# W1 stored in DRAM in the order in which the FFN's loads take it, in a pre-norm attention and FFN layer

### What is the reference?

```python
def attn(x, W_qkv, W_out):            # x 8 x 2048 x 1024, W_qkv 16 x 1024 x 192, W_out 16 x 64 x 1024
    qkv = jnp.einsum('bsd,ndh->bnsh', x, W_qkv)
    q, k, v = jnp.split(qkv, 3, axis=-1)
    attn = jnp.einsum('bnqh,bnkh->bnqk', q, k) * scale
    attn = jax.nn.softmax(attn + mask, axis=-1)          # causal
    out = jnp.einsum('bnqk,bnkh->bnqh', attn, v)
    out = out.reshape(B, -1, S)
    return jnp.einsum('bds,nhd->bsd', out, W_out)
def ffn(x, w1, b1, w2, b2):           # w1 1024 x 4096, w2 4096 x 1024
    h = jax.nn.relu(jnp.einsum('bsd,dw->bsw', x, w1) + b1)
    return jnp.einsum('bsw,wd->bsd', h, w2) + b2
x = x + attn(layernorm(x), W_qkv, W_out)
x = x + ffn(layernorm(x), w1, b1, w2, b2)
```

### Which lines change?

The host hands W1 over as 8 blocks of 512 columns, each 128 partitions by 8 x 512 elements, which is the layout of w1b. Each of the kernel's W1 copies becomes one consecutive piece: 128 rows of 1024 elements for a whole copy (before, 256 rows of 512 elements), 32 rows of 1024 for a quarter (before, 64 of 512). The number, size and order of the copies and the elements that they cover together stay, as do the loads of w1b. A quarter now covers other elements of its block than before.

```diff
-    w1_d = nc.dram_tensor("w1", [D, W1N], F32, kind="ExternalInput")
+    w1_d = nc.dram_tensor("w1", [8, 128, DC * 512], F32, kind="ExternalInput")
...
             def cast(i):
-                k, q = divmod(i, 4)
                 e.dma_start(
-                    AP(w1b_d, k * 128 * DC * 512 + 1024 * q,
-                       [[DC * 512, 128], [512, 2], [1, 512]]),
-                    AP(w1_d, 512 * k + 256 * q * W1N,
-                       [[W1N, 128], [128 * W1N, 2], [1, 512]]),
+                    AP(w1b_d, i * 128 * 1024, [[1024, 128], [1, 1024]]),
+                    AP(w1_d, i * 128 * 1024, [[1024, 128], [1, 1024]]),
                 ).then_inc(w1_cast, 16)
             def cast_quarter(i):
                 e.wait_ge(pe_s, CAST0 + i - 4 * EARLY + 1)
                 if i < 128:
-                    k, dc, r = i // 16, i % 16 // 2, 64 * (i % 2)
                     e.dma_start(
-                        AP(w1b_d, (k * 128 + r) * DC * 512 + dc * 512, [[DC * 512, 64], [1, 512]]),
-                        AP(w1_d, 512 * k + (128 * dc + r) * W1N, [[W1N, 64], [1, 512]]),
+                        AP(w1b_d, i * 32 * 1024, [[1024, 32], [1, 1024]]),
+                        AP(w1_d, i * 32 * 1024, [[1024, 32], [1, 1024]]),
                     ).then_inc(w1_cast, 16)
...
-    w1 = np.ascontiguousarray(np.asarray(L0_ffn_w1, dtype=np.float32))
+    w1 = np.ascontiguousarray(
+        np.asarray(L0_ffn_w1, dtype=np.float32).reshape(DC, 128, 8, 512).transpose(2, 1, 0, 3)
+    ).reshape(8, 128, DC * 512)
```

### Where does the old version spend its time?

How to read it: one execution, slowest core, us unless ns; L and a number is a source line. 1 busy time by engine, 2 the same in 40 slices (tenths; PEclk the granted TensorE clock), 3 DMA queues, 4 the chain that set the end, 5 groups by cost and what they waited for, 6 DMA issues and landing times.

```text
span 859.2 us, 22045 instructions; the slowest of 8 cores (848.6 to 859.2 us)
## 1 busy us (share of the span) xinstructions
PE 804.0 (94%) x9808; PEld 419.8 (49%) x9808; DVE 306.2 (36%) x493; ACT 325.6 (38%) x420; POOL 155.2 (18%) x245
## 2 busy tenths in 40 slices
PE   2999989989899998996999999999999999999998
PEld 1445455655456564664444444444444444444443
DVE  4750234333334433543653006530046410244200
ACT  3563578978799898894010000100000100000000
POOL 0133000445455553003140000400002200000000
PEclk9999999999999999996999999999999999999999
DMA  8999921577666665017734112441114320144010
GB/s 272 294 147 126 118 56 28 47 93 70 91 78 75 80 77 103 4 52 245 249 145 147 37 49 90 146 143 64 37 72 149 143 78 37 37 148 146 13 49 37
DMA packets 32990, 87.53 MB, mean 102 GB/s; under 512 B 6272, under 2 KB 15616, under 8 KB 27904
## 3 DMA queue, kind: packets, MB, share of 16 engines
q0 software_dynamic: 20224, 24.24, 23.2%
q1 hardware_dynamic: 12672, 61.89, 20.6%
HBM read 101.42 MB, written 25.17 MB: 147 GB/s over the span
## 4 chain that ended last, share of the span: by engine, by line
PE 86%; DMA 4%; issue 3%; ACT 2%; DVE 2%; DVEq 1%; SPq 0%; ACTq 0%
PE arena L670 26%; PE arena L646 24%; PE arena L455 10%; PE arena L548 9%; PE arena L512 7%; PE arena L411 4%; DMA x_sb<-x 2%; DMA wstage<-w1b 2%; ACT p_sb L751 2%; PE arena L432 1%; PE arena L567 1%; PE arenab L389 1%; DVE obf_sb L815 1%; PE arena L524 1%; PE arena L488 1%
## 5 line engine op out<-in xcount | busy, mean ns | idle before, releaser
L751 ACT ACTIVATE p_sb<-arena 128x1024 bf16<-128x1024 f32 (+1 forms) x320 | 261.7, 920 | 33.9 <-PE arena L512 18.0
L646 PE MATMUL arena<-lnf_sb,wstage 128*128 128x512 bf16 x1024 | 225.9, 381 | 4.0 <-DMA wstage<-w1b 2.6
L646 PEld LDWEIGHTS arena<-lnf_sb,wstage 128*128 128x128 bf16 x1024 | 99.9, 98 | 123.9 <-issue 7.6
L455 PE MATMUL arena<-lnf_sb,wstage 64*128 64x512 bf16 x896 | 132.5, 381 | 3.3 <-issue 3.3
L894 DVE TENSOR_SCALAR h_sb<-arena,b1c_sb 128x512 bf16<-128x512 f32 x128 | 95.6, 747 | 109.2 <-PE arena L646 108.4
L548 PE MATMUL arena<-v_all,p_sb 64*128 64x65 bf16 x4352 | 113.1, 191 | 9.4 <-issue 5.3
L512 PE MATMUL arena<-qpair,kpair 64*128 64x512 bf16 (+3 forms) x640 | 113.8, 351 | 4.6 <-ACT p_sb L751 3.8
L670 PE MATMUL arena<-lnf_sb,h_sb 128*128 128x512 bf16 x512 | 115.7, 379 | 0.0
L670 PE MATMUL arena<-w2hi_sb,h_sb 128*128 128x512 bf16 x512 | 115.7, 379 | 0.0
L548 PEld LDWEIGHTS arena<-v_all,p_sb 64*128 64x128 bf16 x4352 | 88.7, 95 | 39.3 <-PE arena L548 14.6
L908 DVE TENSOR_TENSOR x_sb<-arena,x_sb 128x512 f32<-128x512 f32 x32 | 22.1, 692 | 198.6 <-PE arena L670 198.6
(11 more groups left out here) (50 smaller groups left out, 431.9 us busy)
## 6 DMA issues: line engine op xcount, KB each, us to landing
wstage<-w1b SPq DMA_DIRECT2D x32, 1024.0 KB, 4.8
x_sb<-x SPq DMA_DIRECT2D x16, 512.0 KB, 20.3
w2b<-w POOLq DMA_DIRECT2D x128, 64.0 KB, 2.7
y<-x_sb SPq DMA_DIRECT2D x32, 256.0 KB, 2.0
w1b<-w POOLq DMA_DIRECT2D x16, 256.0 KB, 24.0
w1b<-w POOLq DMA_DIRECT2D x64, 64.0 KB, 4.0
lnf_sb<-w2b SPq DMA_DIRECT2D x2, 2048.0 KB, 13.9
w2hi_sb<-w2b SPq DMA_DIRECT2D x2, 2048.0 KB, 23.1
```

The source lines that it names most:

```text
L455: mm = e.matmul(bankap(6 + isk), AP(wstage, r * 8192 + ((pair - 1) % 4) * 2048 + dc * 256 + isk * 128, [[8 * 1024, 64], [1, 128]]), lnf_sb ...
L646: mm = e.matmul(bankap(ww % 4, TF), AP(wstage, 4 * ((n // 4) % 2) * 1024 + dc * 512 + (ww % 4) * 128, [[8 * 1024, 128], [1, 128]]), lnf2_s ...
L751: at(e.activation(AP(p_sb, (n % NP) * 1024, [[NP * 1024, 128], [512, 2], [1, w]]), AP(arena, 2 * (n % 2) * 512 + off, [[AR, 128], [512, 2] ...
```

### How fast was the old version?

| what | us |
|---|---|
| time, median of 3 (lowest to highest) | 862.14 (861.87 to 863.17) |
| the profiled execution's own time | 860.7 |
| its span on the slowest core (all cores) | 859.2 (848.6 to 859.2) |
| PE busy | 804.0 (94%) |
| ACT busy | 325.6 (38%) |
| DVE busy | 306.2 (36%) |
| GpSimd's DMA queue, packets and MB | 20224, 24.24 MB, 23.2% of 16 engines' span |
| issue, in the chain that ended last | 3% |
| mean granted TensorE clock, slowest core | 0.986 |

### What was expected?

TensorE was taken to bound the kernel. About 1 us from the first stop, 0.3 from its clock and 0.3 from later stops gave 862.1 - 1.6 = 860.5, rounded to 860.6 us; range 857.6 to 863.3.

### What happened to the run time?

Run time stayed within half a per cent, down by 0.47%.

The changed kernel took 860.16 us (median of 20 runs), the kernel before beside it 865.51 us (20 runs). The ratio is 0.9953, 95% interval 0.9937 to 0.9969: faster by 0.5%. The profiled executions hardly show the gain (860.75 us after, 860.7 before): they come from scattered distributions, and the one of before lies at the fast end of its own. The mean of the eight cores' spans parts the two kernels more cleanly: 856.3 us over 37 executions of the kernel before, 852.2 us over 16 of the changed one; the profiled executions have 854.0 and 852.9.

The account below looks back on a forecast made before the run.

Parts of the forecast that it names:

- TensorE's stops for issue: Attention stage: TensorE halts 3.15, 2.34, 1.24, 1.23 and 2.21 us up to 226 us, inferred to be code late behind transfers.
- nothing waits for the copies themselves: W1 copies: medians to landing, 4.0 against 2.7 us, are latency nobody waits for; copies can only crowd the DMA engines.
- the longer row saves a tenth of the engines' time: W1 quarters: 9.8 engine-us each should near W2's 8.8; DMA share lower by 0.07 from 156 to 217 us.
- the first stop: Attention stage, the 3.15 us halt for issue: may lose about 1 us, and its lowered clock 0.3 us.
- a saturated stretch that ends 4 us sooner: Up to 110 us: a tenth of the 16 whole copies, about 64 engine-us, is 4 us of the stretch.
- the later stops: Attention stage, TensorE's halts for issue after the first, up to 226 us: lose about 0.3 us together.
- The strong case for slower: Sooner transfers let wqk rows and casts meet other fetches; two more 1.2 us stops with a clock drop: 864.5 us; slower 0.09.

### Why was the prediction right, and which term was too small?

The main cause of the gain: W1's 64 quarter copies, issued one a score step from 155 to 216 us, move the same bytes in 32 rows of 1024 elements instead of 64 rows of 512 and so hold the DMA engines less (share 0.80 to 0.65, mean of the cores); TensorE's code then arrives less late and TensorE stops less, 3.9 us a core instead of 6.4 from 130 to 232 us. With the quarters alone changed the kernel took 0.9963 of the time before (0.9925 to 1.0001), with the whole copies alone 1.0008 (0.9977 to 1.0039); with quarters of 128 rows of 256 elements it was slower, 1.0074 (1.0047 to 1.0101). The stops go the same way, 9.7 us a core with those rows of 256. Whether the engines' time or the number of rows and packets delays the code was not parted: they rise together.

- The prediction took TensorE's stops for issue to be code that arrives late behind transfers, and called it an inference. This held: 35 of 40 stops end 1.15 to 1.65 us after a 16 KB packet of the instruction queue, against a tenth of random moments, and TensorE has run some 155 instructions further when such a packet starts than when another does.
- It said that nothing waits for the copies themselves, so that their shorter landing is worth nothing directly. This fits: a quarter landed after 3.1 instead of 4.0 us, no wait for a W1 copy stands on any core's chain from 150 to 330 us, and the gain that the traces show is in the stops and their clock.
- It said that the longer row saves a tenth of the engines' time, by the rate of W2's copies, 8.8 engine-us against 9.8, and forecast a share lower by 0.07. That was half of what came: 0.80 to 0.65, mean of the cores, and 11.5 to 9.6 engine-us a quarter with the wqk loads in it. The core on which it was worked out is one of the two lowest with 0.75, and W2's rows have the right length but are not laid end to end in the bf16 copy; with quarters of such separate rows the share was 0.72, with consecutive ones 0.65. The second half of the fall bought no time that can be told (0.9961 against 0.9953).
- It gave the first stop, at 107 us, a gain of 1.3 us with its clock, through a saturated stretch that ends 4 us sooner. This failed. The mean stop there was 2.46 us before and 2.9 to 3.3 us in the changed kernel and in four others with other forms of the quarters or of the whole copies, also in the one where the whole copies were as before (3.15). The share from 100 to 110 us fell from 1.05 to 0.92, but from 110 to 120 us it rose from 0.32 to 0.49 (means of the cores), and the whole copies landed no sooner (24.7 against 24.0 us).
- It gave the later stops 0.3 us together. That is the term that was mis-sized: from 130 to 232 us they fell from 6.4 to 3.9 us a core, 2.5 us, with some 0.9 us of clock from 205 to 230 us by an estimate. The prediction gives no working for the 0.3 us. A stop seems to be what is left of a packet's delay after the code in hand has run, so a delay that is a little shorter can take a whole stop away; this reading of the size was argued from the packets and not tested.
- That the number came so close, 860.6 forecast and 860.16 measured, is luck. The forecast was a gain of 1.6 us (1.3 at the first stop, 0.3 at the later ones) on a first median of 862.1, which gives 860.5 and not 860.6; by the ratio of 0.9953 the gain is about 4 us on about 864. A base 2 us too low and a gain less than half of the real one met. The prediction also held a change within 0.2% for slightly likelier (0.47) than a faster kernel (0.44), and the measured interval, 0.3% to 0.6% faster, leaves that out.
- The strong case for slower, two more stops of 1.2 us, did not come from this change. A cost of that kind exists, though: quarters in rows of 256 elements brought it, 4.6 us more of stops from 95 to 320 us than the kernel before (13.5 against 8.9) and a ratio of 1.0074. There the copies took more of the engines, and no sooner end of them was the cause.
- Still open: the two profiled executions differ by 1.1 us in mean core span, the timed ones by 4.1 us (856.3 and 852.2). The profiled one of before was a fast one for its kernel (854.0), so what the slower ones among the executions of before lose was not seen in a trace. The size of the gain rests on the timed runs; the pair of traces and the other kernels' profiles show its kind and its sign.

### What carries over to other kernels?

A conversion that nobody waits for still costs time when it crowds the DMA engines while TensorE streams its code: look for stops that nothing releases, set them beside the packets of the instruction queue, and give background copies long rows (here 1024 elements, 4 KB read and 2 KB written, against 512). Cost such a change by the stops that may vanish, on all cores, and not by the fall in the mean share: the kernel whose W1 copies had 2 outermost ran at 0.61 and had twice the stops of the changed one at 0.65. Put a long dimension outermost, since the kernels whose copies had 2 or 4 outermost were slower by 2.6% and 0.6% than the kernel before.

### What was not expected of the hardware?

- Instruction packets of 16 KB take about 1 us each, even in a stop; before a stop their start comes late (9.7 us after the packet before, at 178 us, where 4 to 6 us is usual), and TensorE goes on about 1.4 us after the packet ends.
- At equal bytes, quarters of 64 KB written gave shares from 156 to 217 us of 0.65 (32 rows end to end), 0.72 (32 rows apart) and 0.80 (64 rows apart), in the mean of the cores.
- A copy whose outermost dimension is 2 or 4 over consecutive rows of 1024 came out in 77,568 packets on its queue instead of 13,312, most of them under 512 B, in both forms alike.
- Executions of one unchanged kernel on this chip scatter by several us in the mean over its cores (854.1 to 859.6 us), so one profiled pair can hide a difference of 0.5%.
